# A DLRM tower on 8 cores: unordered field pairs and a quarter of layer 1 in plain float32, layer 0 a whole tile ahead

### What does this kernel compute?

```python
e = jnp.stack([tbl_0[ids[:, 0]], ..., tbl_31[ids[:, 31]]], axis=1)      # 1024 x 32 x 64
hidden = x = e
for i, (w, b) in enumerate([(w0, b0), (w1, b1)]):                       # w0 128 x 1024, w1 128 x 2048
    z = jnp.einsum('bhd,bfd->bhfd', hidden, x).reshape(B, hidden.shape[1] * 32, 64)
    y = jax.nn.relu(jnp.einsum('bcd,oc->bod', z, w) + b[None, :, None])
    if i == 0:
        hidden, direct = y[:, :64, :], y[:, 64:, :]
    else:
        direct = y
    finals.append(direct)
z = jnp.concatenate(finals, axis=1).sum(-1)                             # 1024 x 192
h = jnp.concatenate([z, dense_ctx], axis=1)
h = jnp.maximum(h @ W_top1 + b_top1, 0.0)
h = jnp.maximum(h @ W_top2 + b_top2, 0.0)
y = h @ W_top3
```

### What does the change do?

Layer 0 no longer splits its products: four float32 blocks hold the pairs of fields at distance 0 to 15, once per unordered pair, and one more matmul holds distance 16 (in float32 on 16 rows for the first four tiles, afterwards as a stack of 96 split rows). Distance 16 is multiplied on GpSimd in two sets of three tile pairs each, whose loads are issued one tile ahead. In layer 1 one whole unit of four is float32 (`PLAIN`) and three are split (`SPLIT`); all take their left operand from two arrangements of the hidden rows (`LEFTS`), which ScalarE writes to PSUM straight from layer 0's sums, so that `hid` and its copies by DMA are gone. `xrot` holds eight rotations in three slots, before four rotations in four slots. Layer 0 of tile t+1 is multiplied at the start of tile t's layer 1. The matmuls on zeros ahead of layer 0 and between its first two tiles (`keep_warm`) are gone; gathers for the last four tiles come later, between GpSimd's subtractions.

```diff
+GROUPS = P // FIELDS
+RIGHTS = FIELDS // GROUPS
+UNIT = RIGHTS // 2
+LEFTS = HID // FIELDS
+PLAIN = (0, 0)
+SPLIT = ((0, UNIT), (1, 0), (1, UNIT))
+NSPLIT = len(SPLIT)
+LEFT0_STEP = 4
+X_SLOTS = 3
 OTHER_SLOTS = 2
-PLAIN_BLOCKS = 3
-WARM_BEFORE, WARM_BETWEEN = 7, 16
-EARLY_WRITES = 2 * QUAD
-def build(nc, ids, table, w0_pairs, w1_blocks, W_top1, W_top2, columns, dense, out):
+STACK_SLOTS = 2
+PAIR_TILES = 2
+ALONE = 2 * PAIR_TILES
...
+SETS = ((2, 3, 4), (5, 6, 7))
+SET_AT = (2, 8)
+PAIR_ROWS = HALF * PAIR_TILES
...
-        xrot = sb("xrot", [P, X_SLOTS, ROT, N])
+        xrot = sb("xrot", [P, X_SLOTS, RIGHTS, N])
...
-        left = ps("left", [P, ROT, N])
+        topA = ps("topA", [P, 2 * LEFTS, N])
+        left = topA[:, 0:LEFTS, :]
...
+        def load_x(eng, t, halves, groups=range(GROUPS)):
+            s = t % X_SLOTS
+            for h in halves:
+                for g in groups:
+                    src = x_rows(t, RIGHTS * g + UNIT * h, [[N, FIELDS], [1, UNIT * N]])
+                    eng.dma_start(
+                        xrot[FIELDS * g:FIELDS * (g + 1), s, UNIT * h:UNIT * (h + 1), :].rearrange("p j n -> p (j n)"),
+                        src).then_inc((x_second_in if h else x_first_in)[s], 16)
...
+            pool.wait_ge(alone_made, ALONE_EARLY)
             for t in range(TILES):
-                pool.wait_ge(rest_high, t + 1)
-                at_least(pool, l1_done[PLAIN], t)
-                nc.gpsimd.tensor_tensor(zrl[:], zp[:, REST, :], zrh[:].bitcast(F32), ALU.subtract).then_inc(rest_low, 1)
-                for i in SPLIT:
-                    if t >= TILES - 2 and i != SPLIT[0]:
-                        continue
-                    pool.wait_ge(z_high[i], t + 1)
-                    at_least(pool, l1_done[i], t)
-                    nc.gpsimd.tensor_tensor(zl[:, i, :, :], z[:, i, :, :], zh[:, i, :, :].bitcast(F32),
-                                            ALU.subtract).then_inc(z_low[i], 1)
+                if t in SET_AT:
+                    products_set(SET_AT.index(t))
+                low1(0, t)
+                if t + EARLY_GATHERS < TILES:
+                    gather(t + EARLY_GATHERS, 0)
+                if t in SET_AT:
+                    low_set(SET_AT.index(t))
+                if t < LAST:
+                    low1(1, t)
+                if t + EARLY_GATHERS < TILES:
+                    gather(t + EARLY_GATHERS, 1)
+                if t == 0:
+                    products_alone_late()
+                if t < LAST:
+                    low1(2, t)
...
-            def load_rotations(t):
-                s = t % X_SLOTS
-                for c in range(2):
-                    for h in range(2):
-                        g = 64 * c + 32 * h
-                        src = bass.AP(x_dram.tensor, x_dram.offset + (t * X_ROWS + HALF * c) * N,
-                                      [[N, FIELDS], [STEP * N, ROT], [1, N]])
-                        sp.dma_start(xrot[g:g + 32, s, :, :], src).then_inc(x_in[s], 16)
...
-            def rotate_hidden(t, rotations=(PLAIN, 1, 2)):
-                sp.wait_ge(hid_ready, 2 * t + 2)
-                for i in rotations:
-                    for c in range(2):
-                        sp.dma_start(hid[HID * c:HID * (c + 1), i, :], hid[i:i + HID, 0, :]).then_inc(hid_in[i], 16)
...
+                if t + 1 in SET_AT:
+                    k = SET_AT.index(t + 1)
+                    for m in SETS[k]:
+                        for u in range(PAIR_TILES * m, PAIR_TILES * (m + 1)):
+                            sp.wait_ge(x_written[u], 32)
+                    if k:
+                        sp.wait_ge(set_made, k)
+                    else:
+                        sp.wait_ge(alone_made, ALONE_EARLY)
+                        sp.wait_ge(alone_late_made, 1)
+                    load_set(k)
...
+                    u = t + X_SLOTS
+                    sp.wait_ge(x_written[u], 32)
+                    sp.wait_ge(other_ready, u - OTHER_SLOTS + 1)
+                    load_other(sp, u)
+                    sp.wait_ge(plain_made, 2 * (t + 1))
+                    sp.wait_ge(z_made[1], t + 1)
+                    load_x(sp, u, [0])
+                    sp.wait_ge(z_made[0], t + 1)
+                    sp.wait_ge(z_made[2], t + 1)
+                    load_x(sp, u, [1])
...
-            def hidden_out(t):
+            def hidden_out(t, i):
                 act.wait_ge(l0_done, t + 1)
-                for b in range(2):
-                    at_least(act, left_ready[b], t)
-                for c in range(2):
-                    nc.scalar.activation(hid[HID * c:HID * c + HID, 0, :], y0[DIRECT:OUT, :], ACT.Relu,
-                                         bias=bias0[DIRECT:OUT, :]).then_inc(hid_ready, 1)
+                if i == 0:
+                    at_least(act, plain_made, 2 * t)
+                    at_least(act, z_made[0], t)
+                else:
+                    at_least(act, z_made[1], t)
+                    at_least(act, z_made[2], t)
+                pieces = ((0, 0, HID), (HID, 0, HID)) if i == 0 else tuple(
+                    (FIELDS * g, FIELDS * (1 - g % 2), FIELDS) for g in range(GROUPS))
+                for dst, h, n in pieces:
+                    nc.scalar.activation(left[dst:dst + n, i, :], y0[DIRECT + h:DIRECT + h + n, :], ACT.Relu,
+                                         bias=bias0[DIRECT + h:DIRECT + h + n, :]).then_inc(left_ready[i], 1)
...
-            def round0(t, halves=range(2)):
-                act.wait_ge(z0_made, 2 * t + halves[-1] + 1)
-                at_least(act, l0_done, t - 1)
-                mine = blocks_of(halves)
-                nc.scalar.activation(z0h[:, t % 2, mine, :], z0[:, mine, :], ACT.Copy).then_inc(z0_high, len(halves))
...
+                round1(0, t)
+                if t == 0:
+                    place_other(1)
+                elif t + 2 < TILES:
+                    place_other(t + 2)
+                if t in SET_AT:
+                    round_set(SET_AT.index(t))
+                round1(1, t)
+                round1(2, t)
                 if t + 1 < TILES:
-                    hidden_out(t + 1)
+                    hidden_out(t + 1, 0)
                     direct_out(t + 1)
-                round_rest(t)
-                if t % 2 == 0 and t + 2 < TILES:
-                    stack_pair(t // 2 + 1)
-                round1(0, t)
-                if t + 2 < TILES:
-                    round0(t + 2)
-                round1(1, t)
-                if t % QUAD == 1 and t // QUAD + 1 < QUADS:
-                    round_quad(t // QUAD + 1)
-                if t + 1 < TILES:
-                    place_hidden(t + 1, 0)
-                if t + 2 < TILES:
+                    hidden_out(t + 1, 1)
+                if t == 0:
+                    place_other(2)
+                if t:
                     last_out(t - 1)
-                round1(2, t)
-                if t + 2 >= TILES:
-                    last_out(t - 1)
-                if t + 1 < TILES:
-                    place_hidden(t + 1, 1)
-                if t + 3 < TILES:
-                    place_other(t + 3)
...
-            def low0(t, halves=range(2)):
-                dve.wait_ge(z0_high, 2 * t + halves[-1] + 1)
-                at_least(dve, l0_done, t)
-                mine = blocks_of(halves)
-                nc.vector.tensor_tensor(z0l[:, mine, :], z0[:, mine, :], z0h[:, t % 2, mine, :].bitcast(F32),
-                                        ALU.subtract).then_inc(z0_low, len(halves))
...
+            def products_plain(t, halves):
+                n = UNIT // halves
+                hidden, x = operands(PLAIN, t)
+                at_least(dve, plain_done, t)
+                for h in range(halves):
+                    mine = slice(n * h, n * (h + 1))
+                    nc.vector.tensor_tensor(zp[:, mine, :], hidden[:, mine, :], x[:, mine, :],
+                                            ALU.mult).then_inc(plain_made, 2 // halves)
+            def products1(i, t):
+                hidden, x = operands(SPLIT[i], t)
+                at_least(dve, z_low[i], t)
+                nc.vector.tensor_tensor(z[:, i, :, :], hidden, x, ALU.mult).then_inc(z_made[i], 1)
...
+            for t in range(1, TILES):
+                if t + 1 < TILES:
+                    products0(t + 1)
+                sum_direct(t)
+                products1(0, t)
+                if t > 1:
+                    sum_last(t - 2)
+                products_plain(t, 1)
+                products1(1, t)
                 products1(2, t)
-                if quad_due:
-                    products_quad(k)
-                low0(t + 2)
-                products1(3, t)
-                sum_last(t - 1)
-                if quad_due:
-                    low_quad(k)
...
             def layer0(t):
-                at_least(pe, hid_ready, 2 * t)
-                at_least(pe, direct_summed, t)
-                for j in range(ROT):
```

(186 more changed lines are left out.)

479 lines of the change are left out of this document (215 added, 264 removed).

### What did one profiled run look like?

How to read it: one execution, slowest core, us unless ns; L and a number is a source line. 1 busy time by engine, 2 the same in 40 slices (tenths; PEclk the granted TensorE clock), 3 DMA queues, 4 the chain that set the end, 5 groups by cost and what they waited for, 6 DMA issues and landing times.

```text
span 393.5 us, 3127 instructions; the slowest of 8 cores (385.9 to 393.5 us)
## 1 busy us (share of the span) xinstructions
PE 272.9 (69%) x987; PEld 191.8 (49%) x987; DVE 287.1 (73%) x153; ACT 227.4 (58%) x225; POOL 278.8 (71%) x97
## 2 busy tenths in 40 slices
PE   0005257546834888887868887976897979798796
PEld 0003044334523565655555665654655756575574
DVE  1302345458607999989299999891999998999991
ACT  2102053445804959677369578692787695969242
POOL 2877810523940899989928999897489989998340
PEclk9999778866985999999969999999699999999999
DMA  4374738183442735635445547153535273303000
GB/s 162 53 148 101 153 92 165 56 192 93 85 126 85 166 95 134 141 103 121 128 116 132 120 112 169 57 138 105 135 104 139 76 188 97 80 2 80 0 0 2
DMA packets 31362, 41.83 MB, mean 106 GB/s; under 512 B 12305, under 2 KB 12834, under 8 KB 31346
## 3 DMA queue, kind: packets, MB, share of 16 engines
q1 hardware_dynamic: 29746, 38.74, 40.5%
q0 software_dynamic: 1024, 1.05, 1.5%
q10 hardware_dynamic: 576, 1.84, 1.5%
HBM read 26.93 MB, written 2.10 MB: 74 GB/s over the span
## 4 chain that ended last, share of the span: by engine, by line
DVE 34%; issue 22%; DMA 21%; SPq 12%; ACT 5%; PE 5%; POOL 1%; another core or an unknown queue 1%; DVEq 0%; ACTq 0%; POOLq 0%
DVE z L570 14%; DMA xhigh<-x_rows 13%; SPq L285 7%; DVE z0l L553 6%; DVE zp L570 6%; DMA xoth<-x_rows 5%; DVE z L536 3%; SPq L268 3%; DVE sum_high L589 2%; ACT zh L416 2%; DVE zql L559 2%; DMA id_base<-in_ids 1%; PE y L694 1%; PE y L680 1%; ACT zps L438 1%
## 5 line engine op out<-in xcount | busy, mean ns | idle before, releaser
L246 POOL TENSOR_TENSOR zl<-z,zh 128x2048 fp32r<-128x2048 f32 x44 | 222.3, 5072 | 58.2 <-ACT zh L416 58.0
L416 ACT ACTIVATE zh<-z 128x2048 fp32r<-128x2048 f32 x48 | 91.7, 1910 | 52.3 <-DVE z L570 52.1
L570 DVE TENSOR_TENSOR z<-left,xrot 128x2048 f32<-128x2048 f32 x48 | 109.1, 2276 | 1.2 <-ACT left L450 1.2
L699 PE MATMUL y<-zl,w1h 128*128 128x512 f32 x192 | 56.6, 417 | 32.5 <-POOL zl L246 31.9
L694 PE MATMUL y<-zh,w1h 128*128 128x512 f32 x192 | 78.7, 410 | 0.0
L694 PE MATMUL y<-zh,w1l 128*128 128x512 f32 x192 | 78.0, 406 | 0.0
L553 DVE TENSOR_TENSOR z0l<-z,z0h 128x2048 fp32r<-128x2048 f32 (+1 forms) x17 | 63.1, 3710 | 5.6 <-issue 5.6
L536 DVE TENSOR_TENSOR z<-other,xrot 128x2048 f32<-128x2048 f32 (+1 forms) x17 | 36.5, 2154 | 39.0 <-DMA xrot<-x_rows 39.0
L699 PEld LDWEIGHTS y<-zl,w1h 128*128 128x128 f32 x192 | 34.3, 192 | 51.8 <-POOL zl L246 45.0
L680 PE MATMUL y<-zp,w1p 128*128 128x512 f32 x96 | 45.7, 613 | 1.6 <-DVE sum_high L589 1.6
L694 PEld LDWEIGHTS y<-zh,w1h 128*128 128x128 f32 x192 | 38.5, 201 | 8.8
(11 more groups left out here) (58 smaller groups left out, 264.4 us busy)
## 6 DMA issues: line engine op xcount, KB each, us to landing
xrot<-x_rows SPq DMA_DIRECT2D x64, 256.0 KB, 4.9
hid<-hid SPq DMA_DIRECT2D x96, 128.0 KB, 2.5
xoth<-x_rows SPq DMA_DIRECT2D x32, 128.0 KB
x_rows<-rows SPq DMA_DIRECT2D x32, 64.0 KB, 2.1
z<-in_w ACTq DMA_DIRECT2D x2, 768.0 KB, 7.5
xlow<-x_rows SPq DMA_DIRECT2D x16, 64.0 KB
xhigh<-x_rows SPq DMA_DIRECT2D x16, 64.0 KB
rows<-in_table,table_rows POOLq DMA_INDIRECT x32, 2.8
```

The lines of the kernel that those rows point to most:

```text
L246: nc.gpsimd.tensor_tensor(zl[:, i, :, :], z[:, i, :, :], zh[:, i, :, :].bitcast(F32), ALU.subtract).then_inc(z_low[i], 1)
L416: nc.scalar.activation(zh[:, i, :, :], z[:, i, :, :], ACT.Copy).then_inc(z_high[i], 1)
L570: nc.vector.tensor_tensor(zp[:] if i == PLAIN else z[:, i, :, :], view(left[:, n, :], 0, [[0, ROT], [1, N]]), xrot[:, t % X_SLOTS, :, :], ...
L699: mm = nc.tensor.matmul(y1[:, t % 2, :], w1h[:, i, j, :], zl[:, i, j, :], start=False, stop=(i == SPLIT[-1] and j == ROT - 1))
```

### What were the times without the change?

| what | value |
|---|---|
| time, median of 3 runs (lowest to highest) | 394.94 us (394.35 to 395.86) |
| span of the profiled execution, slowest core (core 5) | 393.5 us |
| spans of the 8 cores | 385.9 to 393.5 us |
| mean granted TensorE clock, cores 0 to 5 / cores 6 and 7 | 0.92 to 0.93 / 0.85 to 0.86 |
| busy: PE, DVE, ACT, POOL | 272.9, 287.1, 227.4, 278.8 us |
| DMA | 41.83 MB, mean 106 GB/s |

### What was predicted before the run?

It took GpSimd's chain of subtractions, fed by ScalarE's rounding, to bound the kernel before, with TensorE as long after the change. It summed 50 + 16 x 16.3 + about 8 = 319 us, range 302 to 342.

### Did it help?

New time over old: 0.771, so faster.

The kernel took 304.97 us (median of 5 runs), before 394.35 us in the same session: a ratio of 0.771, 95% interval 0.767 to 0.776. The profiled execution took 303.0 us on its slowest core, 294.5 on its fastest. In some executions a few cores show a lower granted clock and the time is longer: ratios, and differences worked out from them, are from the other executions alone, and an experiment that had none of these is told by the spans of its cores at the higher clock.

The account below looks back on a forecast made before the run.

Parts of the forecast that it names:

- 16.3 us a tile: Tile length after the change, from 37 split and 8 float32 matmuls on TensorE plus the clock, against 19.2 us before.
- the clock a few per cent under full: TensorE's granted clock, read from the page before, taken to stretch a tile from 15.7 to about 16.3 us.
- The 15.4: GpSimd's need per tile after the change, about 15.4 us, plus some 18 us per run for pairs and late gathers.
- VectorE's 31.3 us of idle time for the pair rows: VectorE lost 31.3 us to xhigh transfers before zq; loads issued a tile early should take this wait off the path.
- 50 us for the first low part: Start until the first zl, estimated at 50 us against 72.4, without warm-up matmuls, z0's parts and first hidden copies.
- The prediction's rival: Transfers pace the tiles: 2.5 MB each at 106 GB/s, 23.6 us a tile, 436 us in all; slower had chance 0.04.
- the prediction's own sum: Whole kernel: 50 us start, 16 tiles of 16.3 us and about 8 us for the end, 319 us.

### Why was the prediction right, and where its terms were off?

**The main cause.** The time fell from 394.4 to 305.0 us by two things that make up most of it. The first is the form of the loads of field rows. Listed with two entries outermost they ran at 50 GB/s on a tenth of the DMA engines, and held the start and, where the pair rows are reloaded, every fourth tile. With the form alone changed the kernel before took 0.939 of its time, 24 us less on the slowest core; six of the eight cores spanned 352 to 356 us in place of 386 to 394. The second is the tile: 15.3 us in place of 19.2 (before, four tiles took 76.9 us, with the form alone still 75.7). Layer 0 and a whole unit of layer 1 in float32 leave GpSimd and VectorE less to round and subtract, and the two no longer hold each other up: with layer 0 in float32 alone three of GpSimd's subtractions in a row took 13.7 us in place of 15.8, and the kernel before 0.935 of its time, 25 us less. Float32 in both layers and the form together, with everything computed, took 0.828 of it, 68 us less, so that float32 gives some 44 us on top of the form. That is 68 of about 90 us.

The last 22 us were not isolated: the gathers, the order of the start, the hidden state without DMA copies and the pairs on GpSimd are all in them. On the slowest core of the profiled executions (324.4 us with float32 and the form, 303.0 us after) 12.6 of the 21.4 us are there by the first low part of tile 1 (80.4 and 67.8 us; the low part is what GpSimd's subtraction leaves of a product after rounding). On that core ScalarE waited 10.94 us in the start ahead of its first hidden rows, for something that the profile puts to no engine of the core; cores without this wait had tile 1's first low part at 63.7 to 69.5 us, against 58.3 to 67.8 after, where no core shows the wait. The rest comes behind it, where four tiles took 66.0 us on a granted clock that fell to 0.81 at times, and 61.2 us after at 1.00.

**The tile's length.** The prediction took 16.3 us a tile from TensorE's matmuls, 37 split and 8 float32, with the clock a few per cent under full. The count was right: 37 x 0.227 + 8 x 0.86 = 15.3 us is what the tiles take, with TensorE busy for all of a 61 us stretch. Of the 1.0 us too much, 0.4 come from taking 0.23 and 0.9 us for the two kinds of matmul, and 0.6 from the clock: after, it is granted 1.00 (2.4 GHz) on every core from 160 to 280 us. In the kernel before, the clock fell where TensorE had waited: on the slowest core it stood idle for 5.14 us ahead of 200.07 us, was granted 0.50 (1.2 GHz) from 200 to 204 us, its matmuls 0.43 us apart, and then 1.00 again, 0.23 us apart. The Trainium skill, "TensorE: Matmul & The Clock Gate", section "What's actually happening", says that the array is throttled by default and that activity lifts the throttle. These rows agree: 0.50 behind the idle time, 1.00 behind the busy stretch. The clock of 0.81 in the kernel with float32 and the new load form is another matter: no idle time stands ahead of it, and what lowers it stays open.

**What bounds it next.** The prediction had TensorE and GpSimd about equal, 15.7 us without the clock's share and 15.4. The 15.4 was too long: it took 5.13 us for each of three subtractions, the mean of before, and with VectorE's subtraction for layer 0 gone they take 4.60 us, 13.8 in all. With one float32 matmul a tile left out, the kernel after took 300.14 us and its late tiles 14.68 us: TensorE sets the tile, but there only 0.63 us ahead of the work on VectorE and ScalarE. In the first tiles GpSimd, with gathers and pair products between its subtractions, sets the pace until 112 us.

**The pair rows.** The prediction read VectorE's 31.3 us of idle time for the pair rows as time on the path. This step failed in its size: with the reloads taken out the kernel took 0.971 of its time, 12 us less. While VectorE waited, GpSimd finished its queue, and VectorE's next two operations ran alone; without the wait they ran against GpSimd's subtractions and took 3.22 and 6.67 us in place of 0.69 and 2.29. One cost stood behind the other; with layer 0 in float32 there is no such subtraction left to collide with.

**The start.** The prediction took 50 us for the first low part, with the warm-up matmuls, layer 0's parts and the first hidden copies gone; it came at 46.0 us on the slowest core, from 72.4. The size was near, but the main reason was not among the three: the median of the cores fell from 69.7 us to 39.5, layer 0 in float32 alone brought it to 68.2, float32 in both layers (reloads left out) to 58.7, and the form of the loads alone to 51.8. That the term came out is in this part luck. For the first low part of tile 1 the form alone moved the median from 100.0 to 75.2 us. Taking layer 0 one tile ahead in the start moved it by 1 or 2 us. Leaving out the hidden copies and two tiles' pair loads moved it by 14 us; pair loads of the slow form were among these, so the copies' own share is not known, and the warm-up matmuls were not tried alone.

**The way to a slower end.** The prediction's rival was that `xrot`, twice as large, paces the tiles at 106 GB/s. It does not: on the slowest core the transfers ran at 154 GB/s on the mean and at 183 between 200 and 240 us, and TensorE did not wait for them in the later tiles. Before, the mean of 106 held stretches of slow loads at 50.

With what was measured, the prediction's own sum gives 46 + 16 x 15.3 + 8 = 299 us for 303 us in the profile.

### What carries over to other kernels?

Before a matmul is split into high and low parts, count what the parts cost on the engines that make them: one float32 matmul of 0.86 us on TensorE stood against three of 0.23 us and a fourth of a rounding (1.9 us) and a subtraction (2.3 to 6.7 us) elsewhere. Idle time in front of a transfer is not yet time to be won: see first what the engine beside it does meanwhile, and whether the two would collide without it. Where the DMA line of a page shows a low busy share while something waits, look at the outermost dimension of that load: with two entries there the last pair load of a reload was issued at 107.6 us and waited for until 120.2 us; the same bytes with 16 entries there landed in 3.1 to 3.4 us.

### What did the hardware show that was not expected?

In these kernels VectorE and GpSimd slowed each other where VectorE read both inputs from SBUF. VectorE's subtraction for layer 0 (z0l) took 2.29 us alone and 6.67 us beside GpSimd's subtraction (zl), and that one up to 6.72 us in place of 4.6; VectorE's products of the same size, with one input in PSUM (`left`, `topA`), took 2.27 to 2.29 us beside it too. The Trainium skill, "SBUF — State Buffer", section "Who interferes with whom", states just this: a VectorE instruction with two SBUF inputs contends with a GpSimd instruction that reads SBUF, one with at most one SBUF input, outside VectorE's two-port modes, does not. The traces agree: 6.67 us against 2.27 to 2.29.

Loads of 64 or 128 KB with two entries outermost kept a tenth of the 16 DMA engines busy and moved 50 GB/s, where the others moved some 200. The Trainium skill, "DMA: Bandwidth & Descriptors", section "Why a DMA increments its semaphore by 16 and not by 1", says that a transfer is spread over the largest number of engines, up to 16, that divides the slowest dimension of both its source and its destination, which gives two here. The busy share of 0.1 agrees.

Two things were seen and not explained. With float32 and the new load form TensorE was busy all of 160 to 240 us on all eight cores, and their clocks, two neighbouring cores alike, went between 1.00 and 0.81. It is not this kernel's work alone that does it: in the profiled execution of the float32 kernel without hidden copies and pair loads, cores 6 and 7 were granted 0.81 from 80 to 200 us with TensorE busy throughout, and cores 0 to 5, with the same instructions, 0.98 to 1.00. So a clock under full is no proof of idle time, and some of the 22 us that stayed unexplained may be of this kind. And with the new load form alone, ScalarE on two cores waited 18.63 and 21.22 us in the start ahead of its first hidden rows (before, at most 4.20; with float32 too, 8.42 to 13.81 on four cores; after, on none), on the second until some 20 us after the end that the profile models for the matmul they wait for, the last of layer 0. Those two cores end last, so that only 24 of some 35 us show in that kernel's time.
